# A graph-attention kernel: tile numbers loaded once per block, and the order scatters spread differently

### What is the reference?

```python
h = (x @ W).reshape(n, HEADS, OUT_DIM)                     # 8 heads of 32
a_src = einsum('nhc,hc->nh', h, att_src); a_dst = einsum('nhc,hc->nh', h, att_dst)
e = leaky_relu(a_src[src] + a_dst[dst], 0.2)               # self loops included
m = segment_max(e, dst); e = exp(e - m[dst])
out = segment_sum(h[src] * (e / segment_sum(e, dst)[dst]), dst)
# second layer: per edge type a matrix Wf[r], Wb[r]; means over dst, then over src
m_forward  = segment_sum((x @ Wf[etype])[src] / deg(dst), dst)
m_backward = segment_sum((x @ Wb[etype])[dst] / deg(src), src)
```

### Which lines change?

VectorE loads the 16 tile numbers of a block once, in `keep`, and holds them in registers for `shift`, `rescale` and the additions, in place of ten loads per block. GpSimd sends no scatter ahead of the attention, four behind the fetches of each block, and the other 288 behind the attention.

```diff
--- before.py
+++ after.py
@@ -24,7 +24,7 @@
 NB = T1 // BL
 LEAD = 15
 LR = 96
-BEFORE = 80
+BESIDE = 4
 assert T1 % BL == 0 and LR % BL == 0
 HW = D + H
 XW = D + 2 * H
@@ -370,8 +370,6 @@
 
             pool.wait_ge(pads_out, 16)
             pool.wait_ge(spot_ready, 1)
-            for c in range(BEFORE):
-                send(c)
             pool.wait_ge(h_out, 16)
             for n in range(T1):
                 b, u = n // BL, n % BL
@@ -380,7 +378,10 @@
                 if b > 1 and u % G == 0:
                     pool.wait_ge(hp_ready, 4 * G + n - 2 * BL + G)
                 fetch(ring[b % 2][:, u, :], h_table, idx1[:, n:n + 1], gath_h[G * (b % 2) + u // G])
-            for c in range(BEFORE, C0):
+                if u == BL - 1:
+                    for c in range(BESIDE * b, BESIDE * b + BESIDE):
+                        send(c)
+            for c in range(BESIDE * NB, C0):
                 send(c)
 
             for d in (0, 1):
@@ -1074,16 +1075,16 @@
                 else:
                     tt(cmv, cmv, by_chunk(gone), ALU.add).then_inc(merged, 1)
 
+            tiles = {}
+
             def keep(b):
 
+                tiles[b % 2] = loads(dve, mybir.EngineType.DVE, tile_of[0][0:1, BL * b:BL * b + BL], NT - 1)
                 dve.wait_ge(merged, b + 1)
-                tiles = None
                 for u in range(BL):
-                    if u % G == 0:
-                        tiles = loads(dve, mybir.EngineType.DVE, tile_of[0][0:1, BL * b + u:BL * b + u + G], NT - 1)
                     if u > 1:
                         dve.wait_ge(vs, S.now - 1)
-                    m = M[u % 2][:, ds(tiles[u % G], 1), :].rearrange("p a h -> p (a h)")
+                    m = M[u % 2][:, ds(tiles[b % 2][u], 1), :].rearrange("p a h -> p (a h)")
                     noted(tt(m, m, cmv[:, u, :], ALU.max))
                 dve.wait_ge(vs, S.now)
 
@@ -1098,13 +1099,13 @@
                     dve.wait_ge(shifted, b + 1)
                     if b > 1:
                         dve.wait_ge(fac_ready, b - 1)
-                    first = loads(dve, mybir.EngineType.DVE, tile_of[0][0:1, BL * b:BL * b + 1], NT - 1)[0]
+                    first = tiles[b % 2][0]
                     old, new = (ADC[k % 2][:, ds(first, 1), H:2 * H].rearrange("p a h -> p (a h)") for k in (b - 1, b))
                     tt(fac[:, 0, :], old, new, ALU.subtract).then_inc(fz_ready, 1)
 
             def rescale(b):
 
-                first = loads(dve, mybir.EngineType.DVE, tile_of[0][0:1, BL * b:BL * b + 1], NT - 1)[0]
+                first = tiles[b % 2][0]
                 dve.wait_ge(fac_ready, b)
                 dve.wait_ge(acc_taken, BL * b + G)
                 acc = ACC[0][:, ds(first, 1), 0:D].rearrange("p a (h c) -> p (a h) c", h=H)
@@ -1173,14 +1174,12 @@
             def attend(g):
 
                 b, q = g // G, g % G
-                first = max(G * g - 2, 0)
-                tiles = loads(dve, mybir.EngineType.DVE, tile_of[0][0:1, first:G * g + 2], NT - 1)
                 dve.wait_ge(p_ready, g + 1)
                 for u in range(G):
 
                     n = G * g + u
                     if n > 1:
-                        add_sum(n - 2, tiles[n - 2 - first])
+                        add_sum(n - 2, tiles[(n - 2) // BL % 2][(n - 2) % BL])
                     rows, to = ring[b % 2][:, G * q + u, :], scaled[:, G * (g % 2) + u, :]
                     tt(to[:, 0:D].rearrange("p (h c) -> p h c", h=H), rows[:, 0:D].rearrange("p (h c) -> p h c", h=H),
                        to[:, D:HW].rearrange("p (h o) -> p h o", o=1).broadcast_to([P, H, HC]), ALU.mult).then_inc(hp_ready, 1)
@@ -1221,8 +1220,8 @@
                 z_step(0, k)
             for g in range(T1 // G):
                 attend(g)
-            for u, tile in enumerate(loads(dve, mybir.EngineType.DVE, tile_of[0][0:1, T1 - 2:T1], NT - 1)):
-                add_sum(T1 - 2 + u, tile)
+            for n in range(T1 - 2, T1):
+                add_sum(n, tiles[n // BL % 2][n % BL])
             v(tt(n0[:, :, :], a_src, a_dst, ALU.add))
             v(stt(n0[:, :, :], n0[:, :, :], 0.2, n0[:, :, :], ALU.mult, ALU.max))
             v(tt(n0[:, :, :], n0[:, :, :], ADC[(NB - 1) % 2][:, :, H:2 * H], ALU.subtract))
```

### Where does the old version spend its time?

How to read it: one execution, slowest core, us unless ns; L and a number is a source line. 1 busy time by engine, 2 the same in 40 slices (tenths; PEclk the granted TensorE clock), 3 DMA queues, 4 the chain that set the end, 5 groups by cost and what they waited for, 6 DMA issues and landing times.

```text
span 2790.1 us, 41101 instructions
## 1 busy us (share of the span) xinstructions
PE 2226.3 (80%) x8381; PEld 1254.6 (45%) x8381; DVE 1715.8 (61%) x6436; ACT 725.5 (26%) x2073; POOL 1624.6 (58%) x1658
## 2 busy tenths in 40 slices
PE   5899658777677777746899999999999777777771
PEld 2433345555455555432344445555555434333430
DVE  7599767888887877777500005555555555555557
ACT  0399723333333333211233332222222000000000
POOL 1187154444444444477777617777777677777770
PEclk7899755676665665667999999999999777786775
DMA  1100232222222222304344446776666533333343
GB/s 62 49 1 0 74 86 64 65 68 66 67 67 63 63 65 65 66 3 133 121 150 149 147 150 203 205 206 203 204 203 204 125 105 106 104 105 105 104 102 60
DMA packets 149396, 292.07 MB, mean 105 GB/s; under 512 B 39298, under 2 KB 58100, under 8 KB 149236
## 3 DMA queue, kind: packets, MB, share of 16 engines
q0 software_dynamic: 72448, 165.59, 24.2%
q1 hardware_dynamic: 76788, 124.61, 12.2%
HBM read 178.22 MB, written 111.85 MB: 104 GB/s over the span
## 4 chain that ended last, share of the span: by engine, by line
PE 35%; POOL 6%; DVE 5%; DMA 5%; issue 3%; DVEq 1%; ACT 0%; POOLq 0%; ACTq 0%
PE PS L548 34%; POOL WR L364 6%; DMA WR<-y_table,rows_of 5%; DVE X L816 1%; DVE n L1244 1%; DVE X L813 0%; DVE ACC L813 0%; DVE ACC L1237 0%; ACT ACC L519 0%; DVE ACC L1275 0%; DVE ACC L1277 0%; DVE ACC L1276 0%; DVE ACC L1301 0%; DVEq L272 0%; DVE X L1348 0%
## 5 line engine op out<-in xcount | busy, mean ns | idle before, releaser
L548 PE MATMUL PS<-WR 128*128 128x257 f32 (+3 forms) x2556 | 1011.9, 512 | 221.5 <-DMA WR<-y_table,rows_of 107.1
L364 POOL DMA_INDIRECT WR<-y_table,rows_of x832 | 789.4, 949 | 342.9 <-issue 207.7
L548 PE MATMUL PS<-WR,arena 128*128 128x512 f32 (+1 forms) x2384 | 908.4, 516 | 31.6 <-ACT ACC L519 18.5
L548 PEld LDWEIGHTS PS<-WR 128*128 128x128 f32 (+2 forms) x2556 | 531.7, 237 | 676.2 <-DMA WR<-y_table,rows_of 315.5
L1301 DVE TENSOR_TENSOR ACC<-ACC,PS 128x257 f32 x816 | 345.9, 424 | 445.0 <-PE PS L548 427.7
L368 POOL DMA_INDIRECT order_table<-load,spot x392 | 427.9, 1091 | 241.6 <-issue 124.7
L548 PEld LDWEIGHTS PS<-WR,arena 128*128 128x128 f32 (+1 forms) x2384 | 362.3, 161 | 443.8 <-issue 286.0
L364 POOL DMA_INDIRECT WR<-h_table,idx x208 | 197.7, 950 | 291.5 <-DVE WR L1185 173.1
L364 POOL DMA_INDIRECT arena<-h_table,idx x208 | 198.2, 953 | 225.5 <-DVE WR L1185 175.3
L548 PE MATMUL PS<-ADC,WR 128*128 x832 | 160.7, 331 | 144.4 <-issue 100.8
L813 DVE TENSOR_SCALAR WR<-spots,lo_of 128x128 f32<-128x128 f16 x832 | 256.8, 309 | 0.1
(11 more groups left out here) (207 smaller groups left out, 1752.0 us busy)
## 6 DMA issues: line engine op xcount, KB each, us to landing
y_table<-ACC SPq DMA_DIRECT2D x200, 256.0 KB, 2.0
y_table<-WR SPq DMA_DIRECT2D x200, 256.0 KB, 2.8
WR<-y_table,rows_of POOLq DMA_INDIRECT x832, 3.0
order_table<-load,spot POOLq DMA_INDIRECT x392
WR<-L_gnn_Wf SPq DMA_DIRECT2D x2, 2048.0 KB, 11.1
WR<-L_gnn_Wb SPq DMA_DIRECT2D x2, 2048.0 KB, 12.2
WR<-h_table,idx POOLq DMA_INDIRECT x208, 2.8
arena<-h_table,idx POOLq DMA_INDIRECT x208, 2.8
```

The lines of the kernel that those rows point to most:

```text
L364: pool.indirect_dma_start(out=to, out_offset=None, in_=table, in_offset=bass.IndirectOffsetOnAxis(ap=column, axis=0)).then_inc(done, 16)
L548: return pe.matmul(*args, **kw)
```

### How fast was the old version?

| | before |
|---|---|
| median of 3 runs | 2795.78 us (2795.03 to 2796.27) |
| profiled execution: time / span | 2792.7 / 2790.1 us |
| VectorE busy, whole span | 1715.8 us (61%) |
| TensorE busy, whole span | 2226.3 us (80%) |
| GpSimd busy, whole span | 1624.6 us (58%) |
| 400 to 1150 us (attention): VectorE / TensorE / GpSimd busy, of 750 us | 601.37 / 571.55 / 336.44 us, granted clock 0.63 |
| 200 to 250 us (edges ordered, scatters beside): VectorE / GpSimd busy, VectorE instructions | 50.00 / 41.69 us, x220 |
| 250 to 300 us (the same, scatters over for most of it) | 50.00 / 18.35 us, x219 |
| 1600 to 1640 us (scatters done, second layer): TensorE / GpSimd busy, of 40 us | 40.00 / 0.00 us |

### What was expected?

The prediction took VectorE to set the attention's pace, busy 601 of 750 us. Gains of 2.5 us per block less 0.7 for the large load left 1.8, times 26 blocks 47 us: 2749 us, range 2704 to 2792.

### Did it help?

New time over old: 0.984, so faster.

| | before | after |
|---|---|---|
| median | 2795.41 us (2794.61 to 2796.27, 4 runs) | 2749.62 us (2748.33 to 2754.68, 4 runs) |
| ratio | | 0.984 (95% interval 0.9822 to 0.9857) |
| profiled execution: span | 2790.1 us | 2746.4 us |
| attention, first to last addition (L1134; L1135 after) | 379.7 to 1231.9: 852.2 us | 378.9 to 1189.1: 810.2 us |
| from there to the end of the span | 1558.2 us | 1557.3 us |

The kernel is 1.6% faster, by 46 us in the medians. Of the 43.7 us between the spans 42.0 lie between the first and the last addition of the attention; what stands ahead of it and behind it takes the same time to within about a microsecond. A line of the changed kernel has the number of before plus one up to the additions (L1135), less one in the scaling of the rows (L1184).

What follows compares the result with a forecast made beforehand.

Steps and rivals of the forecast that it cites:

- The gaps of keep and shift lie on the path: In the attention, VectorE's gaps between keep's loads and behind shift's maximum cost kernel time: 1.1 and 0.45 us per block.
- Half of the gaps before the first additions of the groups count: In attend, 0.95 of 1.9 us per block is gained, because TensorE takes over where VectorE comes sooner.
- The large load: In keep, one load of sixteen numbers costs an estimated 0.7 us more on the path than the load it replaces.
- the prediction's way to a slower kernel: At keep's large load: 0.31 us per number beyond four, 4.1 us for sixteen, 2827 us; slower by over 0.2%: 0.11.
- Rescale was left out of the sum: In the attention, the 2.5 us per block gained counts keep, shift and attend, with no term for rescale.
- The scatters change nothing: Beside the attention, four scatters of about 1.3 us each fit into GpSimd's 8.5 us wait after a block's fetches.
- taking 80 scatters away from the front frees nothing: Ahead of the attention, VectorE issued 220 instructions in 50 us with scatters beside and 219 mostly without.
- an earlier end of the scatters behind the attention gains nothing: Behind the attention, 288 scatters in place of 312 end earlier, but GpSimd was idle from 1600 us on anyway.

### Why was the prediction right in its time, and where terms were off?

The main cause of the gain is the register loads of VectorE in the attention: ten a block became one. With them alone, the scatters as before, the kernel took 0.9824 of the time (0.9804 to 0.9844), 48 us less; with the scatters moved alone it took 1.0025 (1.0015 to 1.0035). The prediction gave 2749 us, and 2749.62 were measured. Step by step:

**The gaps of keep and shift lie on the path.** The prediction took this from TensorE, which sat idle for over 5 us until shift was done, and counted 1.1 and 0.45 us a block. The runs agree. With two loads of sixteen at the start of keep in place of one, VectorE's gap there grew from 24.2 to 52.3 us over the attention, and the kernel by about 30 us (ratio 0.9941 against 0.9835) at the same granted clock, 0.68. The gaps between keep's four loads fell from 28.8 to 1.7 us, 1.08 a block, the one behind shift from 13.2 to 4.3. That is 0.36 a block: shift was counted a little too high.

**Half of the gaps before the first additions of the groups count, 0.95 us a block.** The amount was right: with the groups' loads put back beside the one large load the kernel took 2765.5 us, without them 2741.1. That is 24.4 us or 0.94 a block, with some 8 to 10 us of doubt. The reason fits too. VectorE's named waits for TensorE at the additions were 38.4 us with the groups' loads put back, 51.0 with the loads alone (in its fastest execution) and 58.1 in the changed kernel, so part of the gain was spent waiting for TensorE. The prediction read this from the 22.9 us for which VectorE already waited there between 400 and 1150 us.

**The large load: 0.7 us more on the path than what it replaces.** This is the term that was mis-sized. The load of sixteen took 1.10 us by itself, but the gap before keep grew only from 13.7 to 24.2 us over 25 blocks, 0.42 us a block. The price was estimated from a load of four (0.35 us) and one of six (0.97 us); between six and sixteen it rose by 0.13 us in all. So the prediction's way to a slower kernel, 0.31 us for each number beyond four and 4.1 us for sixteen, did not come about. The Trainium skill, in "DMA: Bandwidth & Descriptors", section "Latency and other measured facts", gives about 600 ns as the floor of such a load. Here loads of one number and of four took 0.32 and 0.35 us, so the measurement decides against it, and only the loads of six and more stand above it.

**Rescale was left out of the sum.** Nothing shows that this was a miss. Behind rescale VectorE idled 10.9 us before, 9.5 with the loads alone and 16.7 in the changed kernel, so the gap there is not the gap of its load. One large load in place of those of keep, shift and rescale was worth 24.0 us in all (2789.52 less 2765.5). The prediction has 22 for keep and shift less the large load (0.85 us times 26).

**The scatters change nothing.** This step failed, if by little. It said that four scatters fit into the 8.5 us for which GpSimd waits "after a block's fetches". That gap lies ahead of the block's last four fetches; the scatters come behind those, where in the block looked at 2.56 us were free, and take 5.2. With the scatters moved alone the kernel was 0.25% slower, 7 us, with the extra in the attention as far as one profile tells (855.9 us against 852.2). It is not shown through which wait this reaches the end: ScalarE's waits for fetched rows were 8.7 us there against 4.6, but with the faster VectorE they were 17.9 us without any scatter beside and 16.1 with four, so they follow the faster consumer more than the scatters. That taking 80 scatters away from the front frees nothing was right: the first addition starts at 379.7 us before and 378.9 after. It was also right that an earlier end of the scatters behind the attention gains nothing: from the last addition to the end it is 1558.2 and 1557.3 us. GpSimd was not idle from 1600 us to the end, though, but only until it began to fetch for the second layer, at 1660.3 us in the kernel before.

The exact agreement of the time is in part luck. The loads were put at 47 us and brought 48, but inside that sum a large load counted about 7 us too dear stands against keep and shift counted about 4 us too high. The scatters, put at nothing, cost 7 us where the ten loads stayed, and an amount that the runs don't resolve beside the faster VectorE. The changed kernel itself stood at ratios of 0.984, 0.9835 and 0.9824 in three sets of runs.

### What carries over to other kernels?

Here a register load left VectorE a gap where little work was queued ahead of it, and loads of a few numbers each repeated that price. Where one row of numbers serves a whole block, load it once and keep the registers: here ten loads a block became one, for 1.6%. Place helper work on a queue by the timeline around its exact place in the program: here an idle time of 8.5 us four fetches earlier did not take the scatters. Where a moved cost changes nothing, double it in place before calling it free, and look in the trace that the doubled thing is really there.

### What did the runs show of the hardware that was not expected?

**A load's time is neither flat nor linear in its numbers**: 0.32 us for one, 0.35 for four, 0.97 for six, 1.10 for sixteen. No run separates the count from the alignment: the loads of six start two numbers ahead of a multiple of four.

**A load can be hidden behind work that is queued ahead of it.** In the kernel before, the load of rescale took 0.32 us and started at 512.9 us, and VectorE's timeline has no gap there:

```profile
513.42 0.18 DVE L1144 TENSOR_TENSOR arena<-WR,PS 128x32 f32<-128x32 f32 x1
513.52 0.42 DVE L1112 TENSOR_TENSOR ACC<-ACC,fac 128x256 f32 x1
```

In keep, whose small maxima take 0.17 us each and wait for one another, the same kind of load left 0.35 to 0.37 us of idle time. The Trainium skill, "Advanced Engine Details and Errata", section "Sequencer Loop", describes that engine instructions go into a queue while control instructions are executed by the sequencer. These two places agree with it.

**TensorE's clock changes its level within every block looked at.** In the kernel with one load per block and the scatters as before TensorE idled 5.02 us until shift was done, to 494.3 us, and 5.37 us in the next block, to 525.1 us. Behind both it ran at half the clock. Windows of that kernel (us; busy and count of TensorE, its weight loads, VectorE, ScalarE and GpSimd; granted clock, DMA share, GB/s), three of the first block and three of the next:

```profile
494.30:501.40 7.10, 6.97 (x32) 5.22 (x33) 6.16 (x34) 2.72 (x10) 0.82 (x1) 0.50 0.05 14
501.40:508.60 7.20, 7.12 (x36) 5.27 (x34) 5.61 (x26) 2.76 (x10) 3.74 (x5) 0.50 0.28 77
508.60:519.70 11.10, 9.11 (x84) 6.22 (x81) 10.82 (x48) 5.02 (x18) 7.52 (x9) 1.00 0.36 99
525.10:532.20 7.10, 6.92 (x32) 5.12 (x33) 6.14 (x33) 2.71 (x10) 0.77 (x1) 0.50 0.01 5
532.30:538.00 5.70, 4.39 (x33) 2.77 (x32) 5.24 (x25) 2.51 (x9) 3.45 (x5) 0.99 0.35 98
538.50:546.20 7.70, 7.40 (x36) 5.49 (x37) 5.14 (x22) 2.51 (x9) 3.49 (x4) 0.56 0.28 71
```

0.50 is the 1.2 GHz level and 1.00 the 2.4 GHz level. In the first block the clock stays low for about 14 us behind the idle time. In the next it rises after about 7 us, and falls again behind a second, shorter idle time of 1.04 us that ends at 538.5 us, so that it is low for about as long, in two pieces.

The kernel's time goes with the clock. Four traces have the one large load in keep. With the scatters beside, the attention took 810.2, 809.6 and 803.2 us at a granted clock of 0.68. With the scatters as before it took 790.3 at 0.71; that is the fastest of five executions, which took 2728.56 us at a mean clock of 0.817, 2739.51 and 2742.88 at 0.812, 2741.1 at 0.811 and 2750.3 at 0.808. These figures don't show which of the two drives the other. They are one more reason why the medians of such kernels are not to be split finer than a few microseconds.
